# A two-layer conditioned attention kernel: transfer order of the lead, gate work of the first batch, and the form of the feed-forward's output product

### What does this kernel compute?

```python
nx = _ln(x, ln1_g, ln1_b) * (1 + sc_m) + sh_m
o1 = _mha(nx, grid..., bias=-|i-j|)          # full attention with a distance bias
o2 = _mha(nx, reg...,  bias=|i-j| <= 1)      # each token and its two neighbours
o3 = _mha(nx, ent...,  bias=same pair)       # the two tokens of a pair
o4 = _mha(nx, sem...,  bias=0)               # full attention
gate = softmax(concat(o1, o2, o3, o4) @ fus_wg + fus_bg)
x = x + g_m * ((gate0 * o1 + gate1 * o2 + gate2 * o3 + gate3 * o4) @ fus_wo)
nx2 = _ln(x, ln2_g, ln2_b) * (1 + sc_f) + sh_f
x = x + g_f * ((silu(nx2 @ ffn_w1) * (nx2 @ ffn_w3)) @ ffn_w2)
q, k, v = heads(_ln(x) @ Wq + bq), ...       # second layer
y = softmax(q, features) @ (softmax(k, tokens)^T @ v)
h = silu(_ln(y) * (1 + scale) + shift) @ out_W + out_b
return x + gate_msa * h
```

### What does the change do?

Of the token weights (`wb` from column 512 on) the first half stays early and the second moves behind the parts of the sem attention, with the constant rows of three of the four `stk` buffers; the gate's bias rows move behind the first reload. The product of token tile 3 goes ahead of the lead pairs. The neighbour shifts are split by side: the keys in iteration 0 as before, the values in iteration 1 after its reload; the large weight transfer moves from iteration 1 to iteration 3. Steps 14 and 15 have their own program order with pairs of turned scores on four PSUM banks, the four transposes of the first batch's attention outputs all in step 14, both output products of the first token pair in step 15, and the gates of that pair on VectorE and ScalarE within step 15. The feed-forward's output product takes the weights as the stationary side and 512 tokens as the moving one, so its result is turned: a copy (`y_copy`) and four transposes (`y_back`) turn it back. The order of the tail's operations and their PSUM banks change with that.

```diff
+PAIRED = STEPS - 2
+FREE_ST = 16 * PAIRED + 4
-T_AT = (5, 7, 9, 11)
-O_AT = (10, 11)
-LEAD = (None, 3, 4, 5, None, 6, None, 7, 8, 9, 10, 11, 12, 13, 14, 15)
+LEAD = (None, 4, 5, 6, None, 7, None, None, 8, 9, 10, 11, 12, 13, 14, 15)
-        OUT_BANKS = ((0, 1, 7), (2, 3, 4), (0, 1, 6), (0, 1, 7))
+        OUT_BANKS = ((0, 1, 7), (2, 3, 4), (5, 0, 1), (2, 3, 4))
+        OUT_T = (0, 1, 0, 1, 5, 0, 1, 7)
+        H_BANKS = ((5, 0), (1, 7))
+        XT2 = (7, 2)
 # sync: the input and row transfers
-            sp.dma_start(wb[:, 512:1536], pk_b[:, 512:1536]).then_inc(sm["wb_in"], 16)
+            sp.dma_start(wb[:, 512:1024], pk_b[:, 512:1024]).then_inc(sm["wb_in"], 16)
+            one = 2 * (G // 2) * S
+            def stack_rows(c0, c1, done):
+                for half in range(2):
+                    sp.dma_start(stk_r[HALF * half + DATA:HALF * (half + 1), c0:c1], stk_c[:, c0:c1]).then_inc(done, 16)
+            stack_rows(0, one, sm["cst0_in"])
-            sp.dma_start(rw[:, R_G:R_BQ], rows[:, R_G:R_BQ]).then_inc(sm["rg_in"], 16)
-            for half in range(2):
-                sp.dma_start(stk_r[HALF * half + DATA:HALF * (half + 1), :], stk_c).then_inc(sm["cst_in"], 16)
...
-            def neighbours():
+            def neighbours(side, done):
...
             for k in range(PARTS):
                 part_out(0, k)
                 part_out(1, k)
-            part_out(2, 0)
             sp.wait_ge(qk_out[0][0], OUTS)
             load(0, 0)
-            sp.dma_start(wc[:, 0:W_W1], pk_c[:, 0:W_W1]).then_inc(sm["wo_in"], 16)
-            part_out(3, 0)
-            for k in range(1, PARTS):
+            sp.dma_start(rw[:, R_G:R_BQ], rows[:, R_G:R_BQ]).then_inc(sm["rg_in"], 16)
+            for k in range(PARTS):
                 part_out(2, k)
                 part_out(3, k)
+                if k == 0:
+                    sp.dma_start(wc[:, 0:W_W1], pk_c[:, 0:W_W1]).then_inc(sm["wo_in"], 16)
+            stack_rows(one, 4 * one, sm["cst_in"])
+            sp.dma_start(wb[:, 1024:1536], pk_b[:, 1024:1536]).then_inc(sm["wb2_in"], 16)
             sp.wait_ge(qk_out[1][0], OUTS)
             load(1, 0)
...
                 if n == 0:
-                    neighbours()
-                elif n == 1:
-                    sp.dma_start(wc[:, W_W1:W_END], pk_c[:, W_W1:W_END]).then_inc(sm["wc_in"], 16)
+                    sp.wait_ge(sm["tok_act"], 3 * NT)
+                    neighbours(0, sm["kv_moved"])
                 if n + 4 < STEPS:
                     sp.wait_ge(sm["a_free"], 2 + 4 * (n + 1))
                     load(n % 4, (n + 4) // 2)
+                if n == 1:
+                    neighbours(1, sm["kv_values"])
+                elif n == 3:
+                    sp.dma_start(wc[:, W_W1:W_END], pk_c[:, W_W1:W_END]).then_inc(sm["wc_in"], 16)
 # scalar
+            def y_copy(b):
+                act.wait_ge(sm["yT_mm"], b + 1)
+                if b > 0:
+                    act.wait_ge(sm["y_mm"], b)
+                act.activation(oev[:, :], bank(6), ACT.Copy).then_inc(sm["yT_sb"], 1)
...
-                    if n == STEPS - 1 and kt == 3:
+                    if n == STEPS - 1 and kt == 2:
                         gate_exp(0)
 # vector
-            for n in range(STEPS):
+            for n in range(STEPS - 2):
                 step_max(n)
+            o_take(0)
+            o_take(1)
+            o_inv(STEPS - 2)
+            o_norm(STEPS - 2, (STEPS - 1) % 2, (STEPS - 1) // 2)
+            o_take(2)
+            o_take(3)
+            gate_logits(0)
+            x1_pair(0)
+            o_inv(STEPS - 1)
+            o_norm(STEPS - 1, STEPS % 2, STEPS // 2)
+            early_stats2(0)
...
-            gate_logits(0)
-            x1_pair(0)
-            gate_logits(1)
             o_inv(STEPS)
             o_norm(STEPS, 1, B * NG)
-            early_stats2(0)
+            gate_logits(1)
             x1_pair(1)
 # tensor
             token_product(1)
             token_product(2)
+            token_product(3)
...
+            def turned_pair(n, kt, j):
+                t = (n, kt + 1) if kt < QT - 1 else (n + 1, 0)
+                if t[0] == STEPS:
+                    return
+                if kt == QT - 1:
+                    pe.wait_ge(m_done[t[0] % 4][j // 2], 32 * (t[0] // 4 + 1))
+                score_t(*t, HEADS[j])
+                score_t(*t, HEADS[j + 1])
+                for f in range(2):
+                    score_t_diag(*t, HEADS[j], f)
+                    score_t_diag(*t, HEADS[j + 1], f)
+            def last_steps():
+                n = STEPS - 2
+                for kt in range(QT):
+                    turned_pair(n, kt, 0)
+                    weighted_behind(n, kt)
+                    turned_pair(n, kt, 2)
+                    if kt == 0:
+                        max_t(n + 1)
+                    if kt == 2:
+                        o_back(n)
+                    out_t(kt)
+                n = STEPS - 1
+                for kt in range(QT):
+                    turned_pair(n, kt, 0)
+                    if kt == 1:
+                        out_product(1)
+                        turned_pair(n, kt, 2)
+                    weighted_behind(n, kt)
+                    if kt != 1:
+                        turned_pair(n, kt, 2)
+                    if kt == 0:
+                        out_product(0)
+                pe.wait_ge(sm["x1_step"], 2)
+                o_back(n)
+                weighted(n, QT - 1)
-            for n in range(STEPS):
+            for n in range(STEPS - 2):
                 step(n)
-            weighted(STEPS - 1, QT - 1)
+            last_steps()
             def ffn_out(b, f):
...
-                for t in range(QT):
-                    ins = pe.matmul(bank(6)[:, P * t:P * (t + 1)], u_sb[:, f, b, P * t:P * (t + 1)],
-                                    w2g[:, b, f, :], start=f == 0 and t == 0,
-                                    stop=f == FT - 1 and t == QT - 1)
-                if f == FT - 1:
-                    ins.then_inc(sm["y_mm"], 1)
+                ins = pe.matmul(bank(6), w2g[:, b, f, :], u_sb[:, f, b, :], start=f == 0, stop=f == FT - 1)
+                if f == FT - 1:
+                    ins.then_inc(sm["yT_mm"], 1)
+            def y_back(b):
+                pe.wait_ge(sm["yT_sb"], b + 1)
+                for t in range(QT):
+                    ins = pe.transpose(bank(6)[:, P * t:P * (t + 1)], oev[:, P * t:P * (t + 1)], ident)
+                ins.then_inc(sm["y_mm"], 1)
```

More of the change, by code:

```diff
@@ L187, in st_bank @@
         def st_bank(step, kt, pos):
-            return 3 + (16 * step + 4 * kt + pos) % 3
+            tile = 16 * step + 4 * kt + pos
+            return 3 + tile % 3 if tile < FREE_ST else 2 + (tile - FREE_ST) % 4
         def token_bank(j):
@@ L283, in neighbours @@
                     end = (NT - 1) * (edge > 0)
[L284 to L289, removed]
+                    for dst, src in ((kv[to:to + BULK, slot, side], kv[at:at + BULK, 1, side]),
+                                     (kv[to + BULK:to + P - 1, slot, side], kv[at + BULK:at + P - 1, 1, side]),
+                                     (kv[edge:edge + 1, slot, side, tile_to:tile_to + NT - 1],
+                                      kv[far:far + 1, 1, side, tile_at:tile_at + NT - 1]),
+                                     (kv[edge:edge + 1, slot, side, end], kv[edge:edge + 1, 1, side, end])):
+                        sp.dma_start(dst, src).then_inc(done, 16)
                 for par in range(2):
-                    sp.dma_start(kv[par::2, 4], kv[1 - par::2, 3]).then_inc(sm["kv_moved"], 16)
+                    sp.dma_start(kv[par::2, 4, side], kv[1 - par::2, 3, side]).then_inc(done, 16)
             for k in range(PARTS):
@@ L435, in local_part @@
                     gp.wait_ge(sm["loc_exp"], 1)
+                    gp.wait_ge(sm["kv_values"], 16 * 10)
                     link(gp.tensor_tensor(lsm[:, :, :], l5[:, 0:4:3, :], l5[:, 1:5:3, :], ALU.add))
@@ L571, in _ @@
             token(2)
+            token(3)
             part2(6)
@@ L671, in o_copy @@
                 act.wait_ge(sm["oT"], t + 1)
-                act.activation(oT_sb[:, t % QT], bank(5 + t % 2 * 2).rearrange("p (i c) -> p i c", i=4), ACT.Copy) \
+                act.activation(oT_sb[:, t % QT], bank(OUT_T[t]).rearrange("p (i c) -> p i c", i=4), ACT.Copy) \
                     .then_inc(sm["oT_sb"], 1)
+            o_copy(4)
             gate_exp(1)
[L677 to L680, removed]
+            for t in range(QT + 1, NT):
+                o_copy(t)
+            gate_exp(2)
             nx2(0)
-            gate_exp(2)
             h_tanh(0, 0)
-            h_tanh(0, 1)
             gate_exp(3)
-            h_tanh(0, 2)
-            h_tanh(0, 3)
+            for f in range(1, FT):
+                h_tanh(0, f)
             nx2(1)
             h_tanh(1, 0)
+            y_copy(0)
             h_tanh(1, 1)
@@ L692, in _ @@
             h_tanh(1, 3)
+            y_copy(1)
             nx3(0)
@@ L838, in step_max @@
```

(114 more changed lines are left out.)

21 lines of the change are left out of this document (10 added, 11 removed).

### Where does the old version spend its time?

One profiled execution on the slowest core, in us unless ns is written; L12 is line 12 of the kernel. 1 busy time (PEld: TensorE's weight loads), 2 busy tenths in 40 slices (PEclk: granted clock), 3 DMA queues, 4 the chain that ended last, 5 costly groups with the idle time before them and its releaser, 6 DMA issues.

```text
span 291.7 us, 5936 instructions
## 1 busy us (share of the span) xinstructions
PE 266.9 (91%) x2196; PEld 129.1 (44%) x2197; DVE 234.0 (80%) x523; ACT 189.2 (65%) x371; POOL 98.0 (34%) x150
## 2 busy tenths in 40 slices
PE   8778998994999998999999899999999799998984
PEld 4445654421333332332433333333434576657773
DVE  3757896994699999999999999999312969886694
ACT  2592346893689888889888878988885422123512
POOL 5362111010559860310524619631840010203130
PEclk9999999997799999999999999999999999999999
DMA  7987990286502102101211101100000000000002
GB/s 245 225 253 237 324 283 5 76 253 182 182 3 59 54 5 56 58 9 50 57 29 30 55 19 41 57 3 2 4 0 2 0 0 3 0 1 0 2 0 72
DMA packets 18103, 21.40 MB, mean 73 GB/s; under 512 B 1974, under 2 KB 16890, under 8 KB 17534
## 3 DMA queue, kind: packets, MB, share of 16 engines
q1 hardware_dynamic: 18076, 21.04, 24.3%
HBM read 10.88 MB, written 6.82 MB: 61 GB/s over the span
## 4 chain that ended last, share of the span: by engine, by line
PE 55%; DVE 31%; ACT 6%; DMA 3%; issue 3%; SPq 1%; POOL 1%; DVEq 0%; ACTq 0%
DVE mneg L781 20%; PE ps L1211 16%; PE ps L1166 12%; PE ps L1188 3%; PE ps L1115 3%; PE ps L1363 2%; DVE x_sb L886 2%; PE ps L1122 2%; ACT parts L597 2%; PE ps L1066 2%; PE ps L1374 2%; PE ps L1223 2%; DMA qk_gq<-parts 1%; PE ps L1304 1%; PE ps L1390 1%
## 5 line engine op out<-in xcount | busy, mean ns | idle before, releaser
L781 DVE TENSOR_REDUCE mneg<-ps 128x1 f32<-128x512 f32 x256 | 159.2, 680 | 16.4 <-PE ps L1176 8.5
L597 ACT ACTIVATE parts<-ps 128x512 f32<-128x512 f32 x256 | 134.0, 592 | 30.1 <-PE ps L1198 18.4
L1166 PE MATMUL ps<-stk 60*128 60x512 bf16 x256 | 80.7, 387 | 10.2 <-DMA stk<-mrow 4.0
L1188 PE MATMUL ps<-stk 63*128 63x512 bf16 x256 | 84.4, 388 | 1.7 <-ACT parts L597 0.7
L1211 PE MATMUL ps<-parts,vb 128*32 128x512 f32 x512 | 69.2, 614 | 0.3 <-ACT oev L588 0.2
L1166 PEld LDWEIGHTS ps<-stk 60*128 60x128 bf16 x256 | 20.0, 93 | 77.1 <-DVE mneg L781 49.1
L378 POOL CAST mprt<-mneg 128x16 bf16<-128x16 f32 x16 | 3.4, 211 | 100.3 <-DVE mneg L781 76.5
L1198 PE MATMUL ps<-cb 64*128 64x64 bf16 (+1 forms) x256 | 29.4, 198 | 0.0
L1176 PE MATMUL ps<-cb 64*128 64x64 bf16 (+1 forms) x256 | 28.1, 196 | 0.0
L1188 PEld LDWEIGHTS ps<-stk 63*128 63x128 bf16 x256 | 21.1, 93 | 13.2 <-ACT parts L597 8.2
L1176 PEld LDWEIGHTS ps<-cb 64*128 64x128 bf16 x256 | 20.9, 95 | 10.8 <-issue 0.3
(11 more groups left out here) (161 smaller groups left out, 361.0 us busy)
## 6 DMA issues: line engine op xcount, KB each, us to landing
kv<-kv SPq DMA_DIRECT2D x2, 896.0 KB
stk<-qk_gk SPq DMA_DIRECT2D x16, 96.0 KB, 2.3
stk<-qk_gq SPq DMA_DIRECT2D x16, 96.0 KB, 2.3
stk<-qk_sk SPq DMA_DIRECT2D x16, 96.0 KB, 2.2
stk<-qk_sq SPq DMA_DIRECT2D x16, 96.0 KB, 2.3
stk<-mrow SPq DMA_DIRECT2D x64, 3.0 KB
kv<-kv SPq DMA_DIRECT2D x2, 512.0 KB
wc<-pk_c SPq DMA_DIRECT2D x1, 1024.0 KB, 5.4
```

What stands on the lines that cost most here:

```text
L597: act.activation(a_buf[:, (4 * n + kt) % A_BUFS, h, :], bank(st_bank(n, kt, pos)), ACT.Exp) \
L781: dve.tensor_reduce(mneg[:, step % 2, r:r + 1], bank(s_bank(step, r)), AX.X, ALU.max, negate=True) \
L1166: ins = pe.matmul(dst, stk[at:at + MROW, u, 1, pair, P * q:P * (q + 1)], stk[at:at + MROW, u, 0, pair, :], start=True, stop=u % 2 == 1)
L1188: ins = pe.matmul(bank(st_bank(step, kt, pos)), stk[at:at + MROW + PARTS, u, 0, pair, P * kt:P * (kt + 1)], stk[at:at + MROW + PARTS, u, 1 ...
```

### How long did it take before?

| what | value |
|---|---|
| median of 3 runs | 293.46 us |
| the profiled execution's own time | 294.11 us |
| its span | 291.7 us |
| PE (TensorE matmul) busy | 266.9 us (91%) |
| DVE (VectorE) busy | 234.0 us (80%) |
| ACT (ScalarE) busy | 189.2 us (65%) |
| POOL (GpSimd) busy | 98.0 us (34%) |
| chain of work that ended last | PE 55%, DVE 31%, ACT 6%, DMA 3%, issue 3% |
| row maxima (L781, DVE) | 256 of 680 ns, 159.2 us; 20% of the chain |
| largest local k and v shifts (kv<-kv) | 2 transfers of 896 KB and 2 of 512 KB |

### What was predicted before the run?

The prediction took VectorE's row maxima to pace the middle, so that TensorE stops there are paid in full. Gains of 2 (shifts) + 0.5 (lead) + 3 (gates) + 1.5 (turned product) = 7 us gave 286.5 us, range 281.5 to 291.0.

### What happened to the run time?

Run time went up by 0.87%.

The changed kernel takes 296.6 us (median of 9 runs, 294.74 to 298.13), beside 293.6 us for the kernel before. The ratio is 1.0087 with a 95% interval of 1.0057 to 1.0116: slower by 0.9%, where 286.5 us had been predicted. The ratio is taken over undisturbed runs only, so it is not quite that of the two medians. The profiled execution took 295.2 us, its span is 293.0 us.

The account below looks back on a forecast made before the run.

Parts of the forecast that it names:

- A stop is paid in full: Middle of the kernel: VectorE's row maxima, one step after another, set the pace, so any TensorE stop there costs its full length.
- the old stop of 4.01 us: TensorE waiting for step 2's row maxima, issued behind the neighbour shifts; queue free some 3 us sooner, most of it goes.
- A new stop of 2 to 3 us on the rows of step 3: Value shifts between a reload and the row maxima of step 3 were expected to stop TensorE 2 to 3 us.
- net 2 us gained in the region: Region of the split neighbour shifts: old stop mostly removed, new stop added, net gain 2 us.
- a clock loss to the old stop: Behind the old stop the granted clock is 0.63 for 6 us; this second loss was put at 1 to 2 us.
- The lead gains 0.5 us: Lead: tile 3's product (1.06 us) moves into a transfer wait, but the queue's bytes and issues stay; 0.5 us counted.
- The first pair's gates in steps 14 and 15 save 3 us: Tail: first pair's gating, logits and sums move into steps 14 and 15, where VectorE is mostly idle; 3 us gained.
- The turned output product saves 1.5 us: End of feed-forward: wider matmuls plus copy and four transposes replace 3.57 us of small ones; with better interleaving, 1.5 us.
- The slower outcome: Value shifts stop TensorE another 4 us with a clock drop, step 15's additions eat the tail's gain; about 295 us, chance 0.05.

### Why was the prediction wrong?

The main cause of the slower kernel is the place of the value shifts in the sync engine's program. The change puts ten of them behind a reload that first waits for its buffer, and ahead of the row maxima of step 3. The rows go out at 82.24 us, TensorE stands 4.51 us, and its clock falls to half. With the value shifts alone moved one iteration on, behind those rows, the kernel took 291.08 us instead of 296.6, and is then faster than the kernel before (ratio 0.9905, interval 0.9864 to 0.9945). With seven eighths of their bytes taken away but the ten issues left, the stop stayed at 4.45 us and the time at 297.81 us; so it is the order and number of issues, each 0.6 to 1.0 us of the engine, and not the bytes of the shifts. The shifts at 75.05 us had no wait of their own and yet went out only behind the reload, whose wait ended at 73.28 us. The Trainium skill says in "DMA: Bandwidth & Descriptors", section "Anatomy of one DMA — SWDGE (gpsimd) path", that DMA engines do not wait on semaphores and that any such wait happens on the issuing sequencer before dispatch; the section describes GpSimd's path, and the trace agrees for the sync engine.

The forecast was 286.5 us, 10 us under the measured time. By the medians about half of this lies in the shifts (2 us to be gained, 3.0 lost) and half in the lead and the tail together (5 us to be gained; the early tile and the tail gave 1.8 us, 293.73 to 291.97, and the moved inputs cost 1.6).

The prediction, step by step:

- A stop is paid in full, since row maxima pace the middle. Right: the 2.1 us by which the changed kernel is late at the maxima of step 4 are still 2.3 us at step 15.
- With only the key half ahead of the row maxima of step 2, the old stop of 4.01 us goes for the most part. Right: the wait is 0.79 us, and the step between the maxima of steps 2 and 3 fell from 15.87 to 11.09 us.
- A new stop of 2 to 3 us on the rows of step 3, net 2 us gained in the region. This is the first failed step: the stop was foreseen and mis-sized, 4.51 us and a spell of half clock, 5.0 us in the step between the maxima, so the region came out at 0.2 us lost in the traces. The prediction had charged a clock loss to the old stop and none to the new one. With the inputs in the old order, the shifts in halves (and the large weight transfer two iterations later) cost 3.0 us by the medians (291.97 to 294.98). The trace understates the loss: in the profiled execution the half clock behind the stop lasted 3.4 us, and 6.8 us in the traces of the kernel with the inputs put back and of the one with the shifts' bytes cut, behind stops of 4.80 and 4.45 us. Its mean granted clock is 0.988, and that run took 295.2 us; over nine runs the kernel has a median clock of 0.983, and its three runs at 0.977 took 296.5 to 298.13 us.
- The lead gains 0.5 us, as the queue has the same bytes and issues to bring out. This is the second failed step: the bytes are the same, but some were moved out of the first 11 us, where the DMA engines are now busy 0.60 of the time and were 0.90, and in among the parts that the second reload waits for; this reload goes out 2.8 us later. The early product of token tile 3 gave its 1 us (maxima of step 1 at 45.73 instead of 46.75 us), and then TensorE waited 2.63 us for the rows of step 0 and ran at half clock for 3.4 us behind that wait; at step 2 it was 1.9 us late. With the old order of the inputs the wait was 0.68 us, the clock stayed full there, and the time was 1.6 us less (294.98 against 296.6). Putting only the constant rows and last weights behind the second reload, or only the first sem part ahead of the first, did not recover it (302.19 and 296.0 us); which mix of the moved transfers costs most stays open.
- The first pair's gates in steps 14 and 15 save 3 us, as VectorE is busy 9.93 of 12.60 us behind them. The third failed step: with the inputs and shifts of before, steps 14 and 15 and the tail together are shorter by only 0.8 us. Work left VectorE's list but hardly the path: the feed-forward's first products start 33.2 us behind the last row maximum, and before they started 33.4 us behind it. Their input is ready 31.7 us behind it, but they use the banks of the third pair's outputs, and TensorE waits 1.68 us for that pair to be accumulated. A busy share was taken as proof of a critical engine. What other banks would give was not tried.
- The turned output product saves 1.5 us. Not borne out: behind VectorE's last gated product it is 2.56 us to the addition into x, where the small products took 2.16 us. The product behind it is shorter, but a copy of 0.60 us and four transposes, 0.66 us together, are now on the path. Its own share of the tail was not isolated.
- The slower outcome was given a chance of 0.05, by a stop of 4 us with a clock drop together with a tail that gains nothing, at 295 us. Both came about in the main: 4.51 us, half clock behind it, and a tail that gains under 1 us.

With the tail and the early token tile alone, the kernel took 291.97 us (ratio 0.9945, interval 0.9905 to 0.9985). So the parts on the compute engines help a little, and the two changes of transfer order cost more than that. Both good parts together, the value shifts behind the rows of step 3 and the inputs in the old order, were not run.

### What carries over to other kernels?

On an engine that issues all transfers in order, ask of each issue which wait stands ahead of it and what urgent transfer stands behind it. Splitting transfers in two halves the bytes but doubles the issues: here ten whole shifts held the engine for 9.3 us, and twice ten halves for 7.0 and 7.1 us. Put bulk issues right behind the urgent ones, into the time in which the engine would wait anyway. Before moving an input to where it is needed, look at what the DMA engines do there: here the move left early DMA time unused, and what waited for transfers later was late. That the one comes wholly from the other was not shown.

### What was not expected of the hardware?

From half size down, the time to issue a shift did not depend on its size: ten took 7.03 us with most of their bytes left out and 7.10 us with all of the value side. At whole size it did: the ten of the kernel before took 9.31 us, single ones up to 2.07 us.

The clock fell to its lower level (1.2 instead of 2.4 GHz) while TensorE was still standing: at about 84.3 us in the changed kernel, which resumed at 84.86, and at about 81.3 us with the inputs put back, which resumed at 84.32. Behind nearly equal stops (4.51, 4.80 and 4.45 us) it stayed there for 3.4 us in the trace of the changed kernel and for 6.8 us in two others, and the nine runs of the changed kernel differ in the same way, with mean clocks of 0.977 to 0.988 and times of 294.74 to 298.13 us. Shorter waits had such a spell too: behind a wait of 2.63 us in the lead, and one of 0.84 us after the next products, the clock was at half for 3.4 us. So a wait costs its length and a spell at half clock, and one trace does not give the price.
